# Message products behind the second half's transposes, and the first weights ahead of x group 3 in SyncE's queue

## The chip, the cores and the metric

The kernel runs on one Trainium2 chip, on all 8 of its cores, each with 4 of the 32 graphs. The cores do not talk to each other. The metric is the device time of the slowest core, in microseconds (us). Each core has five engines that run apart and wait on semaphores: TensorE (PE, with PEld for its weight loads), VectorE (DVE), ScalarE (ACT), GpSimd (POOL) and SyncE (SP), which here only issues DMAs.

## The reference

A layer norm and a ReLU, then one layer of a graph network on `h`, and a residual:

```
h = maximum(layernorm(x), 0)                      # x: 32 graphs x 256 nodes x 128 features
c1 = relu(bn1(conv1d(h^T, conv1_w)))              # kernel size 1: a 128x128 product
x_conv = relu(bn2(conv1d(c1, conv2_w, pad 8)) + h^T)   # 17 taps
s = h @ w_se.T + b_se                             # 3 coordinates per node
A = exp(-|s_n - s_m|^2) * adj
x_nmp = A @ relu(h @ w_msg.T + b_msg)
GRU gates r, z, n from [x_conv, x_nmp] and h
out = x + (1 - z) * n + z * h
```

All is float32; the large products are split into a high and a low part.

## The kernel before

A core has 1024 tokens in 8 tiles of 128 (`xt`), loaded in four groups of two tiles (`x_tok[0..3]`). Groups 0 and 1 are half 0 (tiles 0 to 3), groups 2 and 3 half 1 (tiles 4 to 7). Each engine's program is written by hand in order, and everything between engines goes by semaphores.

**Start.** SyncE issues x groups 0, 2 and 3, then `first_sb` (conv1's weights, the message weights, w_se and the vectors of batch norm and bias in one tensor of 160 KB), then `w2` (1088 KB) and `wg` (576 KB); behind a wait for `w2` come the mask and the residual. ScalarE issues x group 1 and the message bias. All SyncE loads stand in one queue.

**Normalisation.** For each group VectorE takes statistics (`norm_stats`, L364), for each half it makes moments (`norm_moments`, L370, L374). ScalarE makes the deviation (L234), VectorE its reciprocal (`norm_scale`, L378), and then VectorE normalises three tiles of the half (`norm_apply`, L382) while ScalarE does the fourth (`centre` L238, `scaled` L242). TensorE turns the four tiles over into one bank (`transpose_x`, L624), and ScalarE evacuates that bank through a ReLU into `h` (`h_evac`, L246).

**TensorE's order.** It keeps busy from the start with products of `ones` (`warm`, L615). Then transposes of half 0, the two products that put the message bias into banks 4 and 5 (`message_bias`, L632), conv1 of half 0 (`conv1(0)`, L629, which needs h of half 0 and `first_sb`), two message products of bank 4 (`messages(0, 0)`, L639), the transposes of half 1, two message products of bank 5 (`messages(1, 0)`), and conv1 of half 1 (`conv1(1)`), which needs h of half 1. Behind it stand the space coordinates (L648), the other message products, and the 17-tap convolution, the distances, the aggregation and the gates (L610, L605, L666), to the end.

**The affine chain.** VectorE reads the batch norm's vectors in `first_sb` (L460, L461), GpSimd takes a power (L218), VectorE finishes `scale_c` and `bias_c` (L467 to L474). ScalarE's evacuation of conv1 (`conv1_evac`, L250) waits for all six steps. VectorE splits h into `h_hi` and `h_lo` (L387, L391) behind it.

Of the kernel before, what the change touches and what calls it, by code (L numbers as in the profile page):

```python
# [11 lines left out]
HALF_TILES = TILES // 2  # L12
GROUP, GROUPS = 2, 4
MT = N_NODE // P
# [15 lines left out]

FEAT, FGROUP = 32, 3
EPS = 1e-5
WARM_UP, WARM_STATS, WARM_STD = 10, 1, 1
BANK = 512


# [16 lines left out]
def gnn_layer(nc, x_tok, x_chan, mask_t, first, bias_rows, w2, wg, out):  # L53
    f32, f32r = mybir.dt.float32, mybir.dt.float32r
    ALU, ACT, AX = mybir.AluOpType, mybir.ActivationFunctionType, mybir.AxisListType
    ctx = ExitStack()
    with ctx:
        def sb(name, shape, dt=f32):
            return ctx.enter_context(nc.sbuf_tensor(name, shape, dt))

        def sem(name):
            return ctx.enter_context(nc.semaphore(name))
# [3 lines left out]
        wse_sb, vcol = first_sb[:, 2 * P:2 * P + FEAT], first_sb[:, 2 * P + FEAT:FIRST]  # L66
# [11 lines left out]
        scale_c, bias_c, tmp_c = sb("scale_c", [P, 2]), sb("bias_c", [P, 6]), sb("tmp_c", [P, 2])  # L78
# [46 lines left out]
        tr_done, h_done, hh_done, hl_done, c1_mm, c1_act = (  # L125
            sem(n) for n in ("tr_done", "h_done", "hh_done", "hl_done", "c1_mm", "c1_act"))
# [23 lines left out]
        def halves(k):  # L150
            return slice(k * HALF, (k + 1) * HALF)

        def half_tiles(k):
            return slice(k * HALF_TILES, (k + 1) * HALF_TILES)
# [13 lines left out]
        def by_slot(x):  # L168
            return x.rearrange("p (b f n) -> p f b n", b=CORE_B, f=2)

        def slots(x):
            return x.rearrange("p (f b n) -> p f b n", f=2, b=CORE_B)
# [7 lines left out]
        def message_lot(q):  # L180
            return bank[B_MSG[q]][:].rearrange("p (t c) -> p t c", c=P)
# [5 lines left out]

        @block.sync
        def _(sp):
            for g in (0, 2, 3):  # L190
                at = slice(g * GROUP, (g + 1) * GROUP)
                sp.dma_start(xt[:, at], x_tok[g]).then_inc(s_x[g], 16)
            sp.dma_start(first_sb[:], first).then_inc(s_first, 16)
            sp.dma_start(w2_raw[:], w2).then_inc(s_w2, 16)
            sp.dma_start(wg_raw[:], wg).then_inc(s_wg, 16)
            sp.wait_ge(s_w2, 16)
            sp.dma_start(mask[:], mask_t).then_inc(s_mask, 16)
            sp.dma_start(res[:], x_chan).then_inc(s_res, 16)
            for p, (q, at) in enumerate(PARTS[:-1]):
                sp.wait_ge(y_done, p + 1)  # L200
                sp.dma_start(out[:, at], final[:, at]).then_inc(s_out[p], 16)
            for p in range(len(PARTS)):
                sp.wait_ge(s_out[p], 16)
# [156 lines left out]
        def _(dve):  # L360
            def norm_stats(g):
                dve.wait_ge(s_x[g], 16)
                for t in range(GROUP * g, GROUP * (g + 1)):
                    last = dve.bn_stats(stats[:, t], xt[:, t])  # L364
                last.then_inc(st_done, 1)

            def norm_moments(k):
                dve.wait_ge(st_done, 2 * k + 2)
                for t in range(HALF_TILES * k, HALF_TILES * (k + 1)):
                    last = dve.bn_aggr(moments[:, t], stats[:, t])  # L370
                last.then_inc(mom_done, 1)
                dve.wait_ge(mom_done, k + 1)
                at = half_tiles(k)
                dve.tensor_scalar(minus_mean[:, at], moments[:, at, 0:1], -1.0, None, ALU.mult).then_inc(mean_done, 1)  # L374

            def norm_scale(k):
                dve.wait_ge(std_done, k + 1)
                dve.reciprocal(rstd[:, half_tiles(k)], std[:, half_tiles(k)]).then_inc(rstd_done, 1)  # L378
                dve.wait_ge(rstd_done, k + 1)

            def norm_apply(t):
                dve.tensor_scalar(xt[:, t], xt[:, t], moments[:, t, 0:1], rstd[:, t], ALU.subtract, ALU.mult)\  # L382
                    .then_inc(xn_done, 1)

            def h_hi_part(k):
                dve.wait_ge(h_done, k + 1)
                dve.tensor_copy(slots(h_hi[:, halves(k)]), by_slot(h[:, halves(k)])).then_inc(hh_done, 1)  # L387

            def h_lo_part(k):
                dve.wait_ge(hh_done, k + 1)  # L390
                dve.tensor_tensor(slots(h_lo[:, halves(k)]), by_slot(h[:, halves(k)]), slots(h_hi[:, halves(k)].bitcast(f32)),  # L391
                                  ALU.subtract).then_inc(hl_done, 1)
# [59 lines left out]
            for t in (0, 1, 2):  # L452
# [3 lines left out]
                .then_inc(brow_set, 1)  # L456
            norm_stats(3)
            norm_moments(1)
            dve.wait_ge(s_first, 16)
            dve.tensor_scalar(tmp_c[:], vcol[:, V_V1:V_V2 + 1:4], EPS, None, ALU.add).then_inc(affine_chain, 1)  # L460
            dve.tensor_tensor(bias_c[:, 2:4], vcol[:, V_IR:V_IZ + 1], vcol[:, V_HR:V_HZ + 1], ALU.add)\  # L461
                .then_inc(affine_chain, 1)
            norm_scale(1)
            for t in (4, 5, 6):
                norm_apply(t)
            dve.wait_ge(scale_pow, 1)
            dve.tensor_tensor(scale_c[:], scale_c[:], vcol[:, V_G1:V_G2 + 1:4], ALU.mult).then_inc(affine_chain, 1)  # L467
            dve.tensor_copy(bias_c[:, 4:5], vcol[:, V_IN:V_IN + 1])
            dve.tensor_scalar(bias_c[:, 5:6], vcol[:, V_HN:V_HN + 1], 0.5, None, ALU.mult)
            dve.wait_ge(affine_chain, 3)  # L470
            dve.tensor_tensor(tmp_c[:], scale_c[:], vcol[:, V_M1:V_M2 + 1:4], ALU.mult).then_inc(affine_chain, 1)
            dve.tensor_scalar(bias_c[:, 2:4], bias_c[:, 2:4], 0.5, None, ALU.mult).then_inc(affine_chain, 1)
            dve.wait_ge(affine_chain, 5)
            dve.tensor_tensor(bias_c[:, 0:2], vcol[:, V_B1:V_B2 + 1:4], tmp_c[:], ALU.subtract).then_inc(affine_chain, 1)  # L474

            h_hi_part(0)
            h_lo_part(0)
            dve.wait_ge(pad_set, 1)
            dve.wait_ge(c1_act, 1)
# [118 lines left out]
        def _(pe):  # L598
# [14 lines left out]
            def warm(n):  # L613
                for _ in range(n):
                    pe.matmul(bank[B_WARM][:, 0:P], ones[:], ones[:], start=True, stop=True)  # L615

            def transpose_x(k):
                for q in range(HALF_TILES):
                    t = HALF_TILES * k + q
                    if q < HALF_TILES - 1:  # L620
                        pe.wait_ge(xn_done, (HALF_TILES - 1) * k + q + 1)
                    else:
                        pe.wait_ge(xa_done, k + 1)
                    last = pe.transpose(bank[B_TRANS[k]][:, q * P:(q + 1) * P], xt[:, t], ident[:])  # L624
                last.then_inc(tr_done, 1)

            def conv1(k):
                pe.wait_ge(h_done, k + 1)
                pe.matmul(bank[B_CONV1[k]][:], w1_sb, h[:, halves(k)], start=True, stop=True).then_inc(c1_mm, 1)  # L629

            def message_bias(q):
                pe.matmul(message_lot(q), minus_ones[:], minus_brow[:].unsqueeze(1).to_broadcast([P, HALF_TILES, P]),  # L632
                          start=True, stop=False)

            def messages(q, j):
                o = message_lot(q)
                for i in range(j, HALF_TILES, MT):
                    b = (HALF_TILES * q + i) // MT
                    last = pe.matmul(o[:, i], h[:, j * HALF + b * P:j * HALF + (b + 1) * P], wm_sb, start=False,  # L639
                                     stop=i == HALF_TILES - 1)  # L640
                if j == MT - 1:
                    last.then_inc(ms_mm, 1)
# [46 lines left out]
            pe.wait_ge(std_done, 1)  # L689
            warm(WARM_STD)  # L690
            pe.wait_ge(ident_set, 1)
            transpose_x(0)
            pe.wait_ge(minus_ones_set, 1)
            pe.wait_ge(brow_set, 1)
            for q in range(2):
                message_bias(q)
            pe.wait_ge(s_first, 16)
            conv1(0)
            messages(0, 0)
            transpose_x(1)  # L700
            messages(1, 0)
            conv1(1)
            space_points()
            for q in range(2):
                messages(q, 1)
# [119 lines left out]
```

## Time and profile before

| | us |
|---|---|
| median of 3 runs | 52.15 (51.9 to 52.22) |
| profiled execution | 51.88 |
| its span, slowest core (core 2) | 50.1 (49.6 to 50.1) |
| TensorE busy | 44.7 (89% of the span) |
| VectorE busy | 40.8 (81%) |
| ScalarE busy | 27.1 (54%) |
| GpSimd busy | 2.7 (5%) |

The span is from a core's first instruction to its last; the execution's time also holds what lies around it. A busy engine is not yet one that sets the time: what sets it is read from the chain that ended last and from the waits. Times in the rows are us from the span's start unless they are marked ns. What stands in brackets is the idle time ahead of an instruction and what ended it.

### The profile page before, as it was taken

To read this page: it belongs to the slowest core of one execution; us is meant where nothing else is said; L and a number is where in the kernel's file an instruction comes from. 1 tells how busy PE (TensorE), PEld (TensorE's weight loads), DVE (VectorE), ACT (ScalarE), POOL (GpSimd) and SP (SyncE) were. 2 spreads that over 40 slices of the span, in tenths; PEclk is the share of its full clock that TensorE was granted. 3 is DMA by queue.
4 is the path that set the end of the run, shared out by engine and by line. 5 is a ranking of instruction groups with operands and counts; after the bars stand their busy time and mean duration, and the time that the engine had idled before them with its cause. 6 is when DMAs were issued, how large, how long until landed. Compare 5 with 4: busy or idle time off the path is not lost.

```text
span 50.1 us, 792 instructions; the slowest of 8 cores (49.6 to 50.1 us)
## 1 busy us (share of the span) xinstructions
PE 44.7 (89%) x272; PEld 39.0 (78%) x272; DVE 40.8 (81%) x103; ACT 27.1 (54%) x50; POOL 2.7 (5%) x12
## 2 busy tenths in 40 slices
PE   1999997989999999999999999999999999999000
PEld 1999973833988888899987999988878889997000
DVE  2349995959999999999999999999991594899900
ACT  0643529095999994869953920048501905743400
POOL 4400009300000000000000000000000000000000
PEclk9999999999999999999999999999999999999999
DMA  0394999867998100000000000000000000000660
GB/s 0 102 263 63 301 341 345 277 225 132 386 376 324 52 0 0 13 0 0 0 0 0 7 0 0 0 0 0 13 0 0 0 0 0 0 0 0 210 203 6
DMA packets 2068, 4.56 MB, mean 91 GB/s; under 512 B 240, under 2 KB 1552, under 8 KB 1808
## 3 DMA queue, kind: packets, MB, share of 16 engines
q1 hardware_dynamic: 1728, 4.29, 27.9%
q10 hardware_dynamic: 336, 0.21, 1.3%
q8 instruction: 2, 0.03, 0.3%
q14 instruction: 2, 0.02, 0.2%
HBM read 3.98 MB, written 0.52 MB: 90 GB/s over the span
## 4 chain that ended last, share of the span: by engine, by line
PE 87%; ACT 4%; DVE 1%; issue 1%
PE bank L605 44%; PE bank L610 19%; PE bank L615 11%; PE bank L629 4%; PE bank L639 3%; ACT h L246 2%; PE bank L624 2%; PE bank L666 2%; ACT tz L288 1%; PE bank L648 1%; DVE final L431 1%; DVE ones L433 0%; DVE cand L425 0%
## 5 line engine op out<-in xcount | busy, mean ns | idle before, releaser
L615 PE MATMUL bank<-ones 128*128 128x128 f32 x24 | 5.5, 428 | 1.0 <-DVE ones L433 1.0
L615 PEld LDWEIGHTS bank<-ones 128*128 128x128 f32 x24 | 5.2, 331 | 1.0 <-DVE ones L433 1.0
L605 PE MATMUL bank<-xa_hi,wa_hi 128*128 128x256 f32 x14 | 4.0, 285 | 0.0
L605 PE MATMUL bank<-xa_lo,wa_hi 128*128 128x256 f32 x14 | 4.0, 285 | 0.0
L605 PE MATMUL bank<-xa_hi,wa_lo 128*128 128x256 f32 x14 | 4.0, 285 | 0.0
L610 PE MATMUL bank<-dif,w_sum 128*128 128x256 f32 x16 | 3.8, 379 | 0.0
L610 PE MATMUL bank<-mask,msg 128*128 128x256 f32 x16 | 3.6, 379 | 0.0
L259 ACT ACTIVATE xc_hi<-xc 128x512 fp32r<-128x512 f32 x2 | 1.3, 630 | 4.2 <-DVE xc L546 4.2
L605 PE MATMUL bank<-xb_hi,wb_hi 128*128 128x256 f32 x12 | 3.5, 293 | 0.0
L605 PE MATMUL bank<-xb_hi,wb_lo 128*128 128x256 f32 x12 | 3.4, 287 | 0.0
L605 PE MATMUL bank<-xb_lo,wb_hi 128*128 128x256 f32 x12 | 3.4, 286 | 0.0
L610 PEld LDWEIGHTS bank<-dif,w_sum 128*128 128x128 f32 x16 | 2.9, 189 | 0.4
L610 PEld LDWEIGHTS bank<-mask,msg 128*128 128x128 f32 x16 | 3.0, 190 | 0.4
L605 PE MATMUL bank<-h_hi,wg_hi 128*128 128x512 f32 (+1 forms) x8 | 3.1, 383 | 0.0
L364 DVE BATCH_NORM_STATS2 stats<-xt 128x6 f32<-128x128 f32 x8 | 1.8, 282 | 1.3 <-DMA xt<-x_tok 1.3
L276 ACT ACTIVATE tr<-bank,bias_c 128x512 f32<-128x512 f32 x2 | 1.4, 688 | 2.9 <-PE bank L605 2.9
L639 PEld LDWEIGHTS bank<-first_sb,h 128*128 128x128 f32 x16 | 2.1, 191 | 0.9 <-issue 0.9
L288 ACT ACTIVATE tz<-bank,bias_c 128x256 f32<-128x256 f32 (+1 forms) x5 | 2.0, 426 | 1.4 <-PE bank L605 1.4
L255 ACT ACTIVATE bank<-bank 128x512 f32<-128x512 f32 x4 | 2.1, 588 | 1.3 <-PE bank L666 1.3
L629 PE MATMUL bank<-h,first_sb 128*128 128x512 f32 x4 | 2.2, 637 | 0.6 <-ACT h L246 0.6
L605 PE MATMUL bank<-h_lo,wg_hi 128*128 128x512 f32 (+1 forms) x8 | 2.7, 337 | 0.0
L605 PE MATMUL bank<-h_hi,wg_lo 128*128 128x512 f32 (+1 forms) x8 | 2.7, 337 | 0.0
(131 smaller groups left out, 127.7 us busy)
## 6 DMA issues: line engine op xcount, KB each, us to landing
w_raw<-w SPq DMA_DIRECT2D x1, 1088.0 KB, 8.0
mask<-mask_t SPq DMA_DIRECT2D x1, 1024.0 KB, 6.2
wg_raw<-wg SPq DMA_DIRECT2D x1, 576.0 KB, 8.8
res<-x_chan SPq DMA_DIRECT2D x1, 512.0 KB, 7.1
xt<-x_tok SPq DMA_DIRECT2D x3, 128.0 KB, 2.8
out<-final SPq DMA_DIRECT2D x3, 128.0 KB, 2.0
first_sb<-first SPq DMA_DIRECT2D x1, 160.0 KB, 4.5
xt<-x_tok ACTq DMA_DIRECT2D x1, 128.0 KB, 2.7
```

The lines of the kernel that those rows point to most:

```text
L246: act.activation(h[:, halves(k)], bank[B_TRANS[k]][:], ACT.Relu).then_inc(h_done, 1)
L255: act.activation(bank[B_DIST[b]][:], bank[B_DIST[b]][:], ACT.Exp).then_inc(exp_done, 1)
L259: act.activation(xc_hi[:, halves(2 - c)], xc[:, halves(2 - c)], ACT.Relu).then_inc(xch_done, 1)
L276: act.activation(tr[:, halves(1 - c)], bank[B_R[c]][:], ACT.Tanh, bias=bias_c[:, 2:3], scale=0.5)\
L288: act.activation(tz[:, at], bank[B_Z[q]][:, start:start + at.stop - at.start], ACT.Tanh, bias=bias_c[:, 3:4], scale=0.5).then_inc(tz_act, 1)
L364: last = dve.bn_stats(stats[:, t], xt[:, t])
L605: last = pe.matmul(out_, w, x, start=first and q == 0, stop=last_ and q == len(pairs) - 1)
L610: last = pe.matmul(out_, w, x, start=q == 0, stop=q == len(terms) - 1)
L615: pe.matmul(bank[B_WARM][:, 0:P], ones[:], ones[:], start=True, stop=True)
L624: last = pe.transpose(bank[B_TRANS[k]][:, q * P:(q + 1) * P], xt[:, t], ident[:])
L629: pe.matmul(bank[B_CONV1[k]][:], w1_sb, h[:, halves(k)], start=True, stop=True).then_inc(c1_mm, 1)
L639: last = pe.matmul(o[:, i], h[:, j * HALF + b * P:j * HALF + (b + 1) * P], wm_sb, start=False, stop=i == HALF_TILES - 1)
```

## The change

Four pieces, all in the first 10 us of the program:

```
-            for g in (0, 2, 3):
+            def fetch_x(g):
                 at = slice(g * GROUP, (g + 1) * GROUP)
                 sp.dma_start(xt[:, at], x_tok[g]).then_inc(s_x[g], 16)
+
+            fetch_x(0)
+            fetch_x(2)
             sp.dma_start(first_sb[:], first).then_inc(s_first, 16)
+            fetch_x(3)
...
             norm_moments(1)
+            norm_scale(1)
+            norm_apply(4)
             dve.wait_ge(s_first, 16)
             dve.tensor_scalar(tmp_c[:], vcol[:, V_V1:V_V2 + 1:4], EPS, None, ALU.add).then_inc(affine_chain, 1)
             dve.tensor_tensor(bias_c[:, 2:4], vcol[:, V_IR:V_IZ + 1], vcol[:, V_HR:V_HZ + 1], ALU.add)\
                 .then_inc(affine_chain, 1)
-            norm_scale(1)
-            for t in (4, 5, 6):
-                norm_apply(t)
+            norm_apply(5)
+            norm_apply(6)
+            h_hi_part(0)
+            dve.tensor_copy(bias_c[:, 4:5], vcol[:, V_IN:V_IN + 1])
+            dve.tensor_scalar(bias_c[:, 5:6], vcol[:, V_HN:V_HN + 1], 0.5, None, ALU.mult)
             dve.wait_ge(scale_pow, 1)
...
-            h_hi_part(0)
             h_lo_part(0)
...
             for q in range(2):
                 message_bias(q)
+            warm(WARM_FIRST)
             pe.wait_ge(s_first, 16)
             conv1(0)
-            messages(0, 0)
-            transpose_x(1)
+
+            transpose_x(1, range(1))
+            messages(0, 0, range(MT))
+            transpose_x(1, range(1, HALF_TILES))
+            messages(0, 0, range(MT, HALF_TILES))
             messages(1, 0)
             conv1(1)
```

`WARM_FIRST` is 1; `transpose_x` and `messages` take the tiles that they are to do. Nothing else in the computation changes.

TensorE's order around conv1 of half 0 before, where bank1 takes the transposes of half 1 and bank4 and bank5 the messages:

```order
L632 MATMUL bank5<-minus_brow,minus_ones 128x512
L629 MATMUL bank2<-h,first_sb 128x512
L639 MATMUL bank4<-first_sb,h 128x128 x2
L624 MATMUL bank1<-ident,xt 128x128 x4
L639 MATMUL bank5<-first_sb,h 128x128 x2
L629 MATMUL bank3<-h,first_sb 128x512
```

The same place of TensorE's program in the changed kernel (its lines are 5 or 6 further down):

```order
L638 MATMUL bank5<-minus_brow,minus_ones 128x512
L620 MATMUL bank7<-ones 128x128
L635 MATMUL bank2<-h,first_sb 128x512
L629 MATMUL bank1<-ident,xt 128x128
L645 MATMUL bank4<-first_sb,h 128x128
L629 MATMUL bank1<-ident,xt 128x128 x3
L645 MATMUL bank4<-first_sb,h 128x128
L645 MATMUL bank5<-first_sb,h 128x128 x2
L635 MATMUL bank3<-h,first_sb 128x512
```

A product of `ones` is new ahead of conv1, the first transpose stands directly behind conv1, one message product behind that, and the other behind the last transpose.

VectorE's order from the statistics of group 3 to h_hi of half 0, before:

```order
L364 BN_STATS stats<-xt 128x6 x2
L370 BN_AGGR moments<-stats 128x2 x4
L374 TENSOR_SCALAR minus_mean<-moments 128x4
L460 TENSOR_SCALAR tmp_c<-first_sb 128x2
L461 TENSOR_TENSOR bias_c<-first_sb 128x2
L378 RECIPROCAL rstd<-std 128x4
L382 TENSOR_SCALAR xt<-xt,moments,rstd 128x128 x3
L467 TENSOR_TENSOR scale_c<-scale_c,first_sb 128x2
```

and in the changed kernel:

```order
L368 BN_STATS stats<-xt 128x6 x2
L374 BN_AGGR moments<-stats 128x2 x4
L378 TENSOR_SCALAR minus_mean<-moments 128x4
L382 RECIPROCAL rstd<-std 128x4
L386 TENSOR_SCALAR xt<-xt,moments,rstd 128x128
L466 TENSOR_SCALAR tmp_c<-first_sb 128x2
L467 TENSOR_TENSOR bias_c<-first_sb 128x2
L386 TENSOR_SCALAR xt<-xt,moments,rstd 128x128 x2
L391 CAST h_hi<-h 128x512
L472 COPY bias_c<-first_sb 128x1
L473 TENSOR_SCALAR bias_c<-first_sb 128x1
L475 TENSOR_TENSOR scale_c<-scale_c,first_sb 128x2
```

The reciprocal and the first normalised tile of half 1 now stand ahead of the two reads of `first_sb`, and h_hi ahead of the rest of the chain.

SyncE's queue before, from the start of the program:

```order
L192 DMA xt<-x_tok 128x256 x3
L193 DMA first_sb<-first 128x320
L194 DMA w_raw<-w 128x2176
L195 DMA wg_raw<-wg 128x1152
L197 DMA mask<-mask_t 128x2048
```

and in the changed kernel:

```order
L192 DMA xt<-x_tok 128x256 x2
L196 DMA first_sb<-first 128x320
L192 DMA xt<-x_tok 128x256
L198 DMA w_raw<-w 128x2176
L199 DMA wg_raw<-wg 128x1152
L201 DMA mask<-mask_t 128x2048
```

The third load of x and that of `first_sb` have changed places; all behind them stays.

## Rows read from the trace of the kernel before

**Rows 1.** Spans of the cores: span and granted clock of core 3.
```profile
core 3: 50.1 us, clock 1.000
```

**Rows 2.** Chain that ended last, core 2: start, length, what (us).
```profile
7.96 1.10 PE bank L629 x2
...
9.98 0.61 ACT h L246
...
10.63 1.12 PE bank L629 x2
...
46.31 0.64 ACT tz L288 x2
```

**Rows 3.** Timeline of core 2, TensorE: start, us, instruction.
```profile
8.90 0.61 PE L639 MATMUL bank<-first_sb,h 128*128 128x128 f32 x4
9.34 0.60 PE L624 MATMUL bank<-ident,xt 128*128 128x128 f32 x4
```

**Rows 4.** Timeline of core 3, TensorE: conv1 of half 0, of half 1 [idle before].
```profile
8.20 1.12 PE L629 MATMUL bank<-h,first_sb 128*128 128x512 f32 x2 [0.40 <-DMA first_sb<-first]
...
10.89 1.13 PE L629 MATMUL bank<-h,first_sb 128*128 128x512 f32 x2 [0.24 <-ACT h L246]
```

**Rows 5.** Timeline of SyncE's queue: issue of group 3, of first_sb.
```profile
1.62 0.42 SPq L192 DMA_DIRECT2D xt<-x_tok  x1
...
2.09 0.43 SPq L193 DMA_DIRECT2D first_sb<-first  x1
```

**Rows 6.** Stretches of core 3; last column: GB/s that its DMA moved.
```profile
3.00:3.50 0.50, 0.50 (x4) 0.50 (x4) 0.00 (x0) 0.14 (x1) 0.00 (x0) 1.00 1.28 367
...
4.00:4.50 0.50, 0.50 (x4) 0.50 (x4) 0.50 (x4) 0.00 (x0) 0.00 (x0) 1.00 0.17 54
```

**Rows 7.** DMA issues, us to landing: group 3 and first_sb, cores 3, then 2.
```profile
xt<-x_tok SPq DMA_DIRECT2D x1, 128.0 KB, 3.8
...
first_sb<-first SPq DMA_DIRECT2D x1, 160.0 KB, 6.1
...
xt<-x_tok SPq DMA_DIRECT2D x1, 128.0 KB, 4.4
...
first_sb<-first SPq DMA_DIRECT2D x1, 160.0 KB, 4.5
```

**Rows 8.** Timeline of core 3, VectorE.
```profile
5.83 0.86 DVE L382 TENSOR_SCALAR xt<-xt,moments,rstd 128x128 f32<-128x128 f32 x3
...
6.87 0.48 DVE L364 BATCH_NORM_STATS2 stats<-xt 128x6 f32<-128x128 f32 x2
7.38 0.38 DVE L370 BATCH_NORM_AGGREGATE moments<-stats 128x2 f32<-128x6 f32 x4
...
8.18 0.17 DVE L460 TENSOR_SCALAR tmp_c<-first_sb 128x2 f32<-128x2 f32 x1 [0.21 <-DMA first_sb<-first]
8.25 0.15 DVE L461 TENSOR_TENSOR bias_c<-first_sb 128x2 f32<-128x2 f32 x1
```

**Rows 9.** Timeline of core 3, ScalarE: h of half 0, deviation of half 1.
```profile
7.22 0.60 ACT L246 ACTIVATE h<-bank 128x512 f32<-128x512 f32 x1 [0.96 <-PE bank L624]
7.79 0.30 ACT L234 ACTIVATE std<-moments,eps 128x4 f32<-128x4 f32 x1
```

**Rows 10.** Timeline of core 2: ScalarE's deviation, VectorE's reciprocal and applies, half 1.
```profile
7.71 0.29 ACT L234 ACTIVATE std<-moments,eps 128x4 f32<-128x4 f32 x1
...
8.03 0.18 DVE L378 RECIPROCAL rstd<-std 128x4 f32<-128x4 f32 x1 [0.55 <-ACT std L234]
8.25 0.89 DVE L382 TENSOR_SCALAR xt<-xt,moments,rstd 128x128 f32<-128x128 f32 x3
```

**Rows 11.** Timeline of core 2, VectorE: the affine chain's second part, h_hi.
```profile
9.06 0.16 DVE L467 TENSOR_TENSOR scale_c<-scale_c,first_sb 128x2 f32<-128x2 f32 x1
...
9.61 0.42 DVE L387 CAST h_hi<-h 128x512 fp32r<-128x512 f32 x1
```

**Rows 12.** Line 624, core 2: ns min/median/max, first and last start.
```profile
L624 PE MATMUL bank<-ident,xt x8: 273/273/421, 6.3 to 9.7; 128*128 128x128 f32 x8
```

More of the change, by code:

```diff
@@ L32 @@
 EPS = 1e-5
-WARM_UP, WARM_STATS, WARM_STD = 10, 1, 1
+WARM_UP, WARM_STATS, WARM_STD, WARM_FIRST = 10, 1, 1, 1
 BANK = 512
@@ L462, in _ @@
                 .then_inc(affine_chain, 1)
-            norm_scale(1)
-            for t in (4, 5, 6):
-                norm_apply(t)
+            norm_apply(5)
[3 more added lines that the diff above has]
+            dve.tensor_scalar(bias_c[:, 5:6], vcol[:, V_HN:V_HN + 1], 0.5, None, ALU.mult)
             dve.wait_ge(scale_pow, 1)
             dve.tensor_tensor(scale_c[:], scale_c[:], vcol[:, V_G1:V_G2 + 1:4], ALU.mult).then_inc(affine_chain, 1)
-            dve.tensor_copy(bias_c[:, 4:5], vcol[:, V_IN:V_IN + 1])
-            dve.tensor_scalar(bias_c[:, 5:6], vcol[:, V_HN:V_HN + 1], 0.5, None, ALU.mult)
             dve.wait_ge(affine_chain, 3)
@@ L615, in warm, with transpose_x @@
                     pe.matmul(bank[B_WARM][:, 0:P], ones[:], ones[:], start=True, stop=True)
-            def transpose_x(k):
-                for q in range(HALF_TILES):
+            def transpose_x(k, tiles):
+                for q in tiles:
                     t = HALF_TILES * k + q
@@ L624, in transpose_x @@
                     last = pe.transpose(bank[B_TRANS[k]][:, q * P:(q + 1) * P], xt[:, t], ident[:])
-                last.then_inc(tr_done, 1)
+                if HALF_TILES - 1 in tiles:
+                    last.then_inc(tr_done, 1)
             def conv1(k):
@@ L633, in message_bias, with messages @@
                           start=True, stop=False)
-            def messages(q, j):
+            def messages(q, j, tiles=range(HALF_TILES)):
                 o = message_lot(q)
-                for i in range(j, HALF_TILES, MT):
+                for i in tiles[j::MT]:
                     b = (HALF_TILES * q + i) // MT
@@ L691, in _ @@
             pe.wait_ge(ident_set, 1)
-            transpose_x(0)
+            transpose_x(0, range(HALF_TILES))
             pe.wait_ge(minus_ones_set, 1)
```

## The prediction

> **What bounds the kernel now.** I read the spans of the cores first: core 3 is as slow as the profile's own core 2, 50.1 us [rows 1]. The profiled execution took 51.88 us, so 1.78 us lie around the span. The chain of what ended last comes next [rows 2]: it is TensorE nearly throughout. From the second conv1 (10.63) the chain stays on TensorE until ScalarE's last tanh at 46.31; directly ahead of that conv1 it leaves it for ScalarE's evacuation of h (9.98). So whatever moves the start of the second conv1 moves the end by as much, and the reader need look no further right than 11 us.
>
> Then the timelines of that stretch. In core 2 the half-1 transposes are issued from 9.34, behind two message products; h follows on ScalarE at 9.98, and conv1 of half 1 starts at 10.63 [rows 2, 3]. In core 3 conv1 of half 0 starts at 8.20, 0.40 us idle on first_sb, and conv1 of half 1 at 10.89, 0.24 us idle on h [rows 4]. Those two waits are all that can be won.
>
> Last, the queue of SyncE. x group 3 is issued at 1.62, first_sb at 2.09 [rows 5]. They land long after their bytes would need: in core 3 the core's DMA moves 367 GB/s from 3.0 to 3.5 us but only 54 from 4.0 to 4.5 [rows 6]. Group 3, third in the queue, lands 3.8 us (core 3) and 4.4 us (core 2) after its issue; first_sb, fourth, 6.1 and 4.5 us [rows 7]. So the third place lands at 5.42 us (core 3) and 6.02 (core 2), the fourth at 8.18 and 6.59, the latest and the earliest of the eight cores.
>
> **The change part by part.**
>
> *Messages behind the transposes.* Before, two message products stood between conv1(0) and the transposes, now one, and that behind the first transpose. Two of them hold the engine from 8.90 to 9.34 before the transposes start [rows 3], so one is 0.22 us. If the inputs are there, the transposes end 0.22 us earlier and h with them; the moved product runs where the engine sat idle (0.24 us [rows 4]). Gain 0.22 us in every core, conv1(1) at 10.41 in core 2.
>
> *The extra warm-up product.* It has the shape of a message product, 0.22 us. It stands in the gap ahead of conv1(0), 0.40 us in core 3 [rows 4], of which 0.16 is left when first_sb no longer holds conv1 up (0.24 less, below), so it costs between nothing and 0.06 us there, and I take nothing; without any gap it costs 0.22 us.
>
> *Small VectorE operations behind the first apply.* Two operations move from ahead of the reciprocal to between the first and second apply. Their starts are 0.07 us apart [rows 8], so applies 5 and 6 come 0.14 us later after apply 4. The transposes of tiles 5 and 6 then follow closer on VectorE; priced at 0.14 us in the sum. The affine chain for the batch norm now follows h_hi of half 0. Counted from the start of apply 4: applies and small operations 1.03 us, h_hi 0.42, and the chain's own part, 9.06 to 9.61 in core 2 and 0.1 to its last result, make 2.10 us [rows 11]. ScalarE takes 1.03 + 0.53 to reach h and 0.60 in it [rows 8, 9], 2.16 us, before it needs the result. So the chain is hidden by that evacuation, with 0.06 us to spare; without it its 0.42 us would fall on conv1's evacuation.
>
> *The queue.* This is the term that decides. first_sb goes from place four to place three and group 3 the other way; issues stay 0.47 us apart and the bytes up to and with the fourth place are the same sum (688 KB). So I take first_sb to land where group 3 did, at about 5.4 to 6.7 us, and group 3 where first_sb did: 8.18 us in core 3, 6.59 in core 2. What first_sb gives: core 3's conv1(0) no longer waits for it and starts when h is there: in core 2, where h of half 0 is as late and nothing else was waited for, that is at 7.96 [rows 2], 0.24 us earlier than 8.20. What group 3 costs is followed along its users. The trace of before has no late group 3, so its lower bound is no wait at all (group 3 lands before its statistics would start anyway, 6.87 in core 3 [rows 8]) and the upper bound is the fourth place as it stands. I take the upper one, because it is a place in a queue and not a property of the tensor: the group cannot pass the first_sb ahead of it, and the slow stretch behind 4 us [rows 6] lies there whoever stands in the place.
>
> Behind it every step has a row. Landing to statistics about 0 (first_sb at 8.18, its reader at 8.18). Statistics to moments 0.51 (6.87 to 7.38), moments to ScalarE's deviation 0.41 (7.38 to 7.79) [rows 8, 9]; deviation to reciprocal 0.32 (7.71 to 8.03) and on to apply 0.22 (8.03 to 8.25), both in core 2, where nothing else was waited for [rows 10]. Three applies 0.89, and the two small operations 0.14. Last apply to h on ScalarE 0.53 (half 0 in core 3: 5.83 + 0.86 = 6.69 to 7.22) [rows 8, 9]. h to conv1(1) 0.65 (9.98 to 10.63) [rows 2]. Sum: 0.51 + 0.41 + 0.32 + 0.22 + 0.89 + 0.14 + 0.53 + 0.65 = 3.67 us.
>
> So conv1(1) starts at the landing plus 3.67 us or at its own queue's 10.41, whichever is later. Core 3: 8.18 + 3.67 = 11.85 against 10.89, +0.96. Core 2: 6.59 + 3.67 = 10.26, so 10.41, −0.22. The slowest core is core 3: 50.1 + 0.96 = 51.06, and with the 1.78 around it 52.84 us. The median of the runs shown is 52.15, 0.27 above the profiled execution; by that it would be 53.11. I give the middle, 53.0.
>
> A rule of the Trainium skill speaks against this term. The row first: the fourth place lands at 8.18 us in core 3, 6.1 us behind its issue [rows 7], and the sum by it is 52.84. The skill's page "DMA: Bandwidth & Descriptors", section "Anatomy of one DMA — SWDGE (gpsimd) path", gives a transfer as about 2.0 us and its bytes at 436 GB/s. For 688 KB from the first issue that is an estimate of 4.3 us for the fourth place, and the sum by it would be the first rival's 51.66. The trace does not agree (6.59 us is its earliest), and the page's fit is for another issuing engine.
>
> **The rivals.**
>
> *In time: group 3 lands before its readers need it, and the change gains.* For it: at the 367 GB/s of [rows 6] the 128 KB of the group take 0.36 us; third place plus the issue gap of 0.47 and 0.16 MB at that rate (0.45) gives 5.42 + 0.92 = 6.34 in core 3 and 6.94 in core 2. Against it: the fourth place lands 1.8 us later than that in core 3 now [rows 7]. It decides at a landing of 10.41 − 3.67 = 6.74 us for the full gain, and of 10.89 − 3.67 = 7.22 us for no change in core 3. The full gain is core 2's 0.22 us, as core 2 is then the slowest: 51.66, or 51.93 from the median. With a landing near 7 it is 52.0. Chance 0.22 for both, 0.05 of it for a gain over 1%, which takes core 3's 0.24 + 0.22 and as much in core 2. The page of the Trainium skill cited above would have this rival.
>
> *The clock falls back.* TensorE now sits idle between conv1(0) and the first transpose and again ahead of conv1(1), together about 2 us in core 3. The granted clock reads full throughout, but a transpose takes 421 ns at 6.3 us and 273 later [rows 12], so the engine ran at the lower level until then. If it fell back to 1.2 GHz for about as long (5 us), half of that, 2.5 us, comes on top: 55.4 us. Against: the transposes behind the present gaps still take 273 ns, and the new gaps have work between them. Chance 0.04.
>
> *The late group costs less than all of it.* The fourth place is spread between 6.59 and 8.18 us, and the latest can fall to 7.7 in another execution: 11.37 in core 3, +0.48, 52.4 to 52.6. Chance 0.10. *More than that*, a landing above 8.4: 53.4 to 53.9, chance 0.08.
>
> **How the numbers follow.** The main case, 52.6 to 53.4 us, has 0.56. About 1% (0.52 us) is what a measurement of this kernel can tell from no change. Slower by over that: the main case, the later landing, the clock and half of the weaker one, 0.56 + 0.08 + 0.04 + 0.05 = 0.73. Faster by over 1%: 0.05. The rest, 0.22, within. The range takes in the gain of the first rival's milder half and the later landing: 51.9 to 53.6 us.
>
> **What would show it.** In the profile after: first_sb lands by 6.7 us and conv1(0) no longer names it as its releaser; the third landing of x is at 6.6 to 8.2 us; VectorE's second pair of statistics shows a wait on x_tok of 0.5 to 1.3 us in the slow cores; the first half-1 transpose waits on VectorE's apply; conv1(1) starts near 11.8 us in the slowest core and all behind it keeps its distance. Wrong if group 3 lands below 7.2 us in all cores, if another transfer takes the delay, or if conv1(1) moves and the end doesn't.

## Result and the profile after

| | before | changed |
|---|---|---|
| median of the runs, us | 52.18 | 53.24 (52.87 to 53.45) |
| ratio | | 1.0197, 95% interval 1.0155 to 1.0239 |
| profiled execution, us | 51.88 | 53.08 |
| span of the slowest core, us | 50.1 | 51.3 |

The change makes the kernel 2% slower, 1.06 us by the medians. Some executions of either kernel fall in a slower state, in which the cores of a die show a lower granted clock; ratios here and below are taken from the others alone. The chain that ended last in the changed kernel's core 3 (start, length, what) names the cause in its eighth piece, where before the chain began on TensorE [rows 2]:

```profile
1.63 0.42 SPq L196
...
2.10 6.36 DMA xt<-x_tok
...
8.48 0.50 DVE stats L368 x2
...
9.00 0.39 DVE moments L374 x4
...
9.41 0.30 ACT std L238
...
9.74 0.19 DVE rstd L382
...
12.13 1.12 PE bank L635 x2
...
47.81 0.64 ACT tz L292 x2
```

Group 3 is in flight until 8.46 us, and everything behind it follows with gaps of at most 0.04 us. Conv1 of half 1 (line 635 in the changed kernel) starts at 12.13; from there to the last tanh it takes 35.68 us, as before (10.63 to 46.31 in [rows 2]). So nothing was lost or won right of conv1.

Timeline of the changed kernel's core 3, first TensorE, which answers to [rows 4]:

```profile
8.42 1.10 PE L635 MATMUL bank<-h,first_sb 128*128 128x512 f32 x2
10.36 0.33 PE L629 MATMUL bank<-ident,xt 128*128 128x128 f32 x1 [0.84 <-DVE xt L386]
...
11.29 0.83 PE L645 MATMUL bank<-first_sb,h 128*128 128x128 f32 x6
12.13 1.12 PE L635 MATMUL bank<-h,first_sb 128*128 128x512 f32 x2
```

The wait on first_sb ahead of conv1 of half 0 is gone (0.40 us before), and a wait on VectorE's first apply has come ahead of the first half-1 transpose. Conv1 of half 0 itself does not start earlier (8.42 us against 8.20), as h of half 0 came later in this execution: it ends at 8.27, in [rows 9] at 7.82. VectorE's own row, which answers to [rows 8], says whom VectorE waited for:

```profile
8.48 0.49 DVE L368 BATCH_NORM_STATS2 stats<-xt 128x6 f32<-128x128 f32 x2 [1.07 <-DMA xt<-x_tok]
```

The landings of first_sb and of group 3 in core 3, which answer to [rows 7] (KB, us from issue to landing; issued at 1.63 and 2.10):

```profile
first_sb<-first SPq DMA_DIRECT2D x1, 160.0 KB, 5.1
...
xt<-x_tok SPq DMA_DIRECT2D x1, 128.0 KB, 6.4
```

The two have changed places in time as in the queue: first_sb at 6.7 us, group 3 at 8.46. The spans of three cores show that it isn't one core's mishap:

```profile
core 0: 50.1 us, clock 1.000
...
core 3: 51.3 us, clock 1.000
...
core 5: 51.2 us, clock 0.998
```

In core 5 group 3 lands 6.2 us behind its issue. In core 0 it takes 4.5 us (6.6 us of the span), VectorE does not wait for it, and the core's span is 50.1 us, that of the slowest core before.

### The profile page after: what moved, and what is told of

It reads as the page before. It is cut to its first block, busy times and chain, and to the rows that moved or that the text cites. A ratio compares the mean times of both kernels' runs of the same rounds, so it can differ in the third digit from the quotient of the medians.

```text
span 51.3 us, 796 instructions; the slowest of 8 cores (50.0 to 51.3 us)
## 1 busy us (share of the span) xinstructions
PE 45.3 (88%) x274; PEld 38.5 (75%) x274; DVE 40.9 (80%) x103; ACT 27.3 (53%) x50; POOL 2.5 (5%) x12
## 2 busy tenths in 40 slices
DMA packets 2068, 4.56 MB, mean 89 GB/s; under 512 B 240, under 2 KB 1552, under 8 KB 1808
## 4 chain that ended last, share of the span: by engine, by line
PE 73%; DMA 12%; DVE 4%; SPq 2%; ACT 2%; issue 1%
PE bank L610 43%; PE bank L615 19%; DMA xt<-x_tok 12%; PE bank L645 4%; PE bank L635 2%; PE bank L672 2%; PE bank L629 2%; SPq L192 2%; ACT tz L292 1%; PE bank L654 1%; DVE stats L368 1%; DVE final L435 1%; SPq L196 1%; DVE moments L374 1%; DVE xt L386 1%
## 5 line engine op out<-in xcount | busy, mean ns | idle before, releaser
L629 PE MATMUL bank<-ident,xt 128*128 128x128 f32 x8 | 1.9, 311 | 1.2 <-DVE xt L386 1.2
L629 PEld LDWEIGHTS bank<-ident,xt 128*128 128x128 f32 x8 | 1.0, 140 | 2.5 <-DVE xt L386 1.7
L610 PEld LDWEIGHTS bank<-xa_hi,wa_hi 128*128 128x128 f32 x14 | 2.6, 188 | 0.1
```

Of the source, the lines that this page charges most:

```text
L610: last = pe.matmul(out_, w, x, start=first and q == 0, stop=last_ and q == len(pairs) - 1)
```

## Experiments

**Which part of the change costs.** Three kernels ran on one chip beside the kernel before.

The queue edit alone, on the kernel before:

```
-            for g in (0, 2, 3):
...
+            fetch_x(0)
+            fetch_x(2)
             sp.dma_start(first_sb[:], first).then_inc(s_first, 16)
+            fetch_x(3)
```

> The kernel before with the queue edit alone (first_sb third, x group 3 fourth), TensorE and VectorE in their old order. If the fourth place is what costs: group 3 lands at 6.6 to 8.5 us, conv1 of half 1 starts 3.53 us behind the latest landing (3.67 less the 0.14 us of small VectorE operations, which now lie ahead of the reciprocal), and the time is 52.9 to 53.1 us, +0.7 to +1.0 on the kernel before. If instead the new order on the engines costs the time: no change, 52.1 to 52.3 us.

Measured: 52.88 us against 52.14, ratio 1.014 (1.010 to 1.0181). VectorE's statistics and then TensorE's conv1 of half 1 in its core 5:

```profile
8.41 0.49 DVE L368 BATCH_NORM_STATS2 stats<-xt 128x6 f32<-128x128 f32 x2 [1.29 <-DMA xt<-x_tok]
```
```profile
11.93 1.12 PE L633 MATMUL bank<-h,first_sb 128*128 128x512 f32 x2 [0.24 <-ACT h L250]
```

They lie 3.52 us apart, against the 3.53 expected. The queue edit alone makes 0.74 us of the loss. Beside the changed kernel's 1.06 us this leaves 0.3, of which 0.14 are the two small VectorE operations that the late group now waits behind; the rest is within what two such comparisons can differ by (their intervals overlap).

All the rest without the queue edit: the changed kernel with

```
             fetch_x(0)
             fetch_x(2)
-            sp.dma_start(first_sb[:], first).then_inc(s_first, 16)
             fetch_x(3)
+            sp.dma_start(first_sb[:], first).then_inc(s_first, 16)
```

(written as the loop of the kernel before).

> The changed kernel with the old queue order (x group 3 third, first_sb fourth); all edits on TensorE and VectorE stay. If the queue is what costs: group 3 lands at 5.4 to 6.7 us, conv1 of half 1 is 0.15 to 0.35 us earlier than before, and the time is 51.8 to 52.1 us, slightly under the kernel before. If the engine edits cost: above 52.5 us.

Measured: 52.05 us against 52.14, ratio 0.9979 (0.9948 to 1.001); a second time:

> The changed kernel with the old queue order once more, since its gain was within the interval (0.9979, from 0.9948 to 1.001). If the step on TensorE gives the priced 0.22 us: 0.996. If it gives nothing: 1.000.

52.10 against 52.16, ratio 0.9976 (0.9944 to 1.0009). Each interval just reaches 1; the two agree, and together they speak for a gain of a little over 0.1 us. The mean span of the eight cores, over the executions that enter the ratios, says the same: 49.91 us against 50.05, and 49.88 against 50.07. So the edits on TensorE and VectorE cost nothing by themselves, and without the queue edit there is no loss.

The order of messages and transposes alone, on the kernel before:

```
...
-            messages(0, 0)
-            transpose_x(1)
+            transpose_x(1, range(1))
+            messages(0, 0, range(MT))
+            transpose_x(1, range(1, HALF_TILES))
+            messages(0, 0, range(MT, HALF_TILES))
```

> The kernel before with one edit alone: one message product moved behind the transposes of half 1 and one behind the first of them; no extra warm-up product, old VectorE order, old queue. Expected by the priced gain of one message product: conv1 of half 1 starts 0.22 us earlier in every core, 51.9 to 52.0 us. Rival: the products wait on VectorE's third apply, and nothing is gained.

Measured: 52.15 against 52.14, ratio 0.9992 (0.9968 to 1.0015). Its core 0 shows the step itself at work:

```profile
8.11 1.10 PE L630 MATMUL bank<-h,first_sb 128*128 128x512 f32 x2 [0.31 <-ACT h L246]
...
10.55 0.70 PE L630 MATMUL bank<-h,first_sb 128*128 128x512 f32 x1
```

Conv1 of half 0 and of half 1 start 2.44 us apart, in the kernel before's core 2 it was 2.67 [rows 2]. Seven of the eight cores show this (2.44 to 2.47 us; before, 2.66 to 2.70); in core 3 VectorE waited for group 3 and it is 2.77. Yet the time did not fall by 0.22 us: the interval leaves room for 0.17 at most. A wait for first_sb elsewhere does not explain it. The slowest core of this execution, core 5, waits 0.64 us for first_sb and has the gain all the same:

```profile
8.49 1.13 PE bank L630 x2
...
10.96 1.13 PE bank L630 x2
```

That is 2.47 us. Its first_sb landed at 8.45 us, though, and the latest in the trace of the kernel before landed at 8.18, which hides the gain in a comparison of these two traces. Over all twelve executions the mean span of the eight cores is 49.97 us against 50.05, so the average core did not gain 0.2 us either. Where the rest of the 0.22 us goes is open.

**Why the fourth place is late.** The changed kernel with the two loads behind group 3 held back until it has landed:

```
             fetch_x(3)
+            sp.wait_ge(s_x[3], 16)
             sp.dma_start(w2_raw[:], w2).then_inc(s_w2, 16)
             sp.dma_start(wg_raw[:], wg).then_inc(s_wg, 16)
```

> The changed kernel, but the loads of w2 and wg are issued only when x group 3 has landed, so nothing stands behind group 3 in the queue. It tells why the fourth place is late. If the load behind it is the cause: group 3 lands by about 6 us in all cores and VectorE's wait for it is gone. If the slow stretch behind 4 us comes whatever stands behind: group 3 lands at 6.6 to 8.5 us as now. The time itself gets worse either way, since w2 comes 2 us or more later: 53 to 56 us.

Measured: group 3 lands 4.3 or 4.4 us behind its issue in seven cores, 3.3 in the eighth, so at 6.5 us or earlier. Core 3:

```profile
xt<-x_tok SPq DMA_DIRECT2D x1, 128.0 KB, 4.4
```

The same load in the same place took 6.4 us above. The time got worse, ratio 1.0323 (1.0272 to 1.0374), as TensorE then waits 1.0 to 1.6 us for w2's tap sums in five cores; in core 3:

```profile
PE bank L616 <- DVE w_sum L403: 1.2, 1, 1.2
```

About 2 us of the lateness in the slow cores is thus the work of the large loads that are issued behind; the other part, 4.3 us for 128 KB with nothing behind, stays. As all eight cores held their loads back at once, this does not tell a core's own queue from the traffic of all cores together.

Two of the experiments below have first_sb in the third place with w2 directly behind it, where the changed kernel has group 3 in between. There first_sb takes 4.6 to 6.1 us (group 3 behind w2) and 4.4 to 6.6 us (group 3 on ScalarE's queue), in the changed kernel 4.4 to 5.1. The slowest of them, in core 5 of the second:

```profile
first_sb<-first SPq DMA_DIRECT2D x1, 160.0 KB, 6.6
```

So the third place is as late as the fourth once w2 stands directly behind it. By these landings it is the large load right behind that makes a place slow, and not its number.

**How a late group 3 is paid.** Group 3 one place further back, behind w2:

```
-            fetch_x(3)
             sp.dma_start(w2_raw[:], w2).then_inc(s_w2, 16)
+            fetch_x(3)
             sp.dma_start(wg_raw[:], wg).then_inc(s_wg, 16)
```

> The changed kernel with x group 3 one place further back, behind w2's 1088 KB. It measures the rate at which a late group 3 is paid. If the chain is as worked out: conv1 of half 1 starts 3.67 us behind the latest landing, which should be near w2's, 11.0 to 11.6 us, and the time is landing + 3.67 + 39.15 + 1.8, 55.5 to 56.3 us. If part of the delay is absorbed later in TensorE's queue: clearly less. If TensorE's clock fell back in the wait of 5 us ahead of it: the first products behind it take 421 ns in place of 273, and the time is above 57 us.

Measured: 58.72 us, 2.4 us above the upper end of what the chain alone gives. The landing is where it was expected, 11.58 us in core 3, but conv1 of half 1 starts 4.72 us behind it, at 16.30 in the chain. The stretches of that core (length, busy us of PE, PEld, DVE, ACT and POOL, then the granted clock, DMA share, GB/s) show why:

```profile
12.00:13.00 1.00, 0.00 (x0) 0.00 (x0) 0.77 (x7) 0.46 (x2) 0.00 (x0) 0.87 0.58 176
13.00:14.00 1.00, 0.52 (x3) 0.52 (x4) 0.96 (x7) 0.55 (x2) 0.34 (x1) 0.50 0.84 344
...
19.00:20.00 1.00, 1.00 (x10) 1.00 (x7) 1.00 (x3) 0.49 (x2) 0.00 (x0) 0.72 0.03 8
20.00:21.00 1.00, 1.00 (x8) 0.92 (x7) 1.00 (x3) 1.00 (x3) 0.00 (x0) 1.00 0.00 0
```

TensorE had been idle for 4.84 us; its granted clock falls from full to one half (2.4 to 1.2 GHz) between 12 and 13 us, stays there with the engine busy, and is back at full by 20. The chain from the first half-1 transpose to the products behind the messages:

```profile
13.48 0.47 PE bank L629
...
20.39 6.08 PE bank L615 x28
```

That is 6.91 us, where the changed kernel's chain takes 4.56 (10.36 to 14.92). To test it, the wait was filled:

```
             conv1(0)
+            warm(20)
             transpose_x(1, range(1))
```

> The kernel with x group 3 behind w2, as in x3_last, plus 20 warm-up products between conv1 of half 0 and the first half-1 transpose, which fill some 4.4 us of TensorE's wait of 4.8 us. It asks why x3_last cost 2.4 us more than its late landing. If TensorE's clock fell back in the wait: the products behind it take 273 ns again, conv1 of half 1 starts 3.67 us behind the landing and the time is 55.8 to 56.6 us. If something else behind the late group costs (VectorE, later loads): still about 58.7 us.

Measured: 56.51 us; this set of runs gave no ratio against the kernel before. The pieces of its slowest core's chain, and a stretch of that core:

```profile
9.33 4.46 PE bank L620 x40
...
13.81 0.33 PE bank L629
...
15.59 1.13 PE bank L635 x2
...
18.37 6.08 PE bank L615 x28
```
```profile
13.00:14.00 1.00, 0.98 (x10) 0.79 (x9) 0.80 (x6) 0.88 (x3) 0.01 (x1) 1.00 0.00 0
```

The granted clock stays full, the statistics start at 11.94 in that core and conv1 at 15.59, 3.65 us later, and the stretch from the first transpose is 4.56 us again, 2.35 less than without the dummy products. The landings differ between the two executions, so the fairest comparison is from the start of the statistics to the end of the span: 45.2 us without the dummy products (core 3), 43.0 with them (core 7), 42.8 in the changed kernel (core 3). The 2.4 us beyond the chain were the clock.

**Out of the queue.** Group 3 on ScalarE's queue, behind group 1 and the 16 KB of the message bias:

```
-            fetch_x(3)
...
             act.dma_start(brow[0:FEAT], bias_rows).then_inc(s_row, 16)
+            act.dma_start(xt[:, 3 * GROUP:4 * GROUP], x_tok[3]).then_inc(s_x[3], 16)
```

> The changed kernel with x group 3 issued on ScalarE's queue, third there behind x group 1 and the 16 KB of the message bias, at about 1.65 us (as on SyncE's before); first_sb stays third on SyncE's. If the place in a queue is what made group 3 late: it lands at 4.5 to 6.0 us, VectorE never waits for it, first_sb lands by 6.7, and the time is 51.8 to 52.1 us. If the bytes ahead of it in all queues together set it: 6.6 to 8.5 us as in the changed kernel, 53 us.

Measured: the ratio is 1.0772 (1.0725 to 1.0818), and neither expectation held. Landings of first_sb and of group 3 in core 4, issued at 1.63 and 1.65:

```profile
first_sb<-first SPq DMA_DIRECT2D x1, 160.0 KB, 5.0
xt<-x_tok ACTq DMA_DIRECT2D x1, 128.0 KB, 7.9
```

Over the eight cores group 3 takes 4.6 to 8.1 us, over 6.4 in seven of them. In core 4 it lands at 9.5 us, a microsecond behind the worst of the changed kernel, and TensorE, idle for 2.74 us, falls to the lower clock:

```profile
11.41 0.33 PE L629 MATMUL bank<-ident,xt 128*128 128x128 f32 x1 [2.74 <-DVE xt L386]
```
```profile
11.00:12.00 1.00, 0.58 (x4) 0.50 (x4) 0.99 (x6) 0.48 (x2) 0.41 (x1) 1.00 0.71 135
12.00:13.00 1.00, 1.00 (x6) 0.93 (x6) 0.93 (x8) 0.20 (x1) 0.99 (x3) 0.51 0.70 279
```

With first_sb on ScalarE's queue in its stead and group 3 third on SyncE's, the other went late:

> The changed kernel with first_sb on ScalarE's queue behind x group 1 and the message bias, and x group 3 third on SyncE's. Both land at 5 to 6.7 us if the place decides, and neither VectorE nor TensorE waits for them: 51.8 to 52.1 us, the same as with group 3 on ScalarE's queue.

Measured: ratio 1.044 (1.0414 to 1.0467); first_sb, issued third on ScalarE's queue, lands 6.5 to 9.3 us later, and conv1 of half 0 waits for it in seven cores. Landing and wait in core 4, then the same wait in cores 5 and 3:

```profile
first_sb<-first ACTq DMA_DIRECT2D x1, 160.0 KB, 9.3
```
```profile
10.97 2.07 PE L635 MATMUL bank<-h,first_sb 128*128 128x512 f32 x2 [2.93 <-DMA first_sb<-first]
...
9.46 1.85 PE L635 MATMUL bank<-h,first_sb 128*128 128x512 f32 x2 [1.80 <-DMA first_sb<-first]
...
10.52 1.13 PE L635 MATMUL bank<-h,first_sb 128*128 128x512 f32 x2 [2.15 <-DMA first_sb<-first]
```

In cores 4 and 5 conv1 takes nearly twice as long as in core 3, and the granted clock is 0.50 behind the wait; in core 3 it stays at 1.00 although TensorE was idle for longer than in core 5.

So in nearly all cores a small load in the second queue comes later than in the fourth place of the first, once the first queue has large loads in it. The Trainium skill's page "DMA: Bandwidth & Descriptors", section "Queues, rings and completion order", says that each DMA engine takes its queues in turn, a packet at a time. That would let packets of w2 in between those of the small load, which in SyncE's queue stand ahead of all of w2. The landings agree with it, but no run here held w2 back with a load on ScalarE's queue, so this cause is argued only.

**A version that beats both?** Old queue order, and w2 and wg held until x group 2 has landed, to free the fourth place from the load behind it:

```
             fetch_x(3)
             sp.dma_start(first_sb[:], first).then_inc(s_first, 16)
+            sp.wait_ge(s_x[2], 16)
             sp.dma_start(w2_raw[:], w2).then_inc(s_w2, 16)
```

> The changed kernel with the old queue order (x group 3 third, first_sb fourth) and w2 and wg issued only when x group 2 has landed, at about 4 us. With less load behind it, first_sb lands at 6.0 to 6.8 us in all cores instead of 6.6 to 8.4, and TensorE does not wait for it. w2 lands 0.5 to 1.5 us later than 10.6 to 12.0; the tap sums need it at about 12.2. If it is in time: 51.7 to 52.0 us; if not, 52.2 to 53.2 us.

Measured: 52.39 against 52.22, ratio 1.0025 (0.9997 to 1.0052). first_sb lands 4.3 to 4.9 us behind its issue in all cores, by 7.0 us, and TensorE nowhere waits for it. But w2 is late: VectorE's tap sums in core 4 start at 13.09, and TensorE waits for them:

```profile
13.09 1.29 DVE L403 TENSOR_TENSOR w_sum<-w_raw 128x512 f32<-128x512 f32 x2 [1.37 <-DMA w_raw<-w]
```
```profile
PE bank L616 <- DVE w_sum L403: 0.9, 1, 0.9
```

The same with `s_x[0]` in place of `s_x[2]`:

> The changed kernel with the old queue order and w2 and wg issued only when x group 0 has landed (3.2 to 3.9 us), less late than behind group 2. Expected: first_sb at 6.5 to 7.3 us, w2 0.3 to 0.5 us earlier than behind group 2, that is 12.0 to 12.6 us, so TensorE waits for the tap sums in fewer cores: 51.9 to 52.2 us. If w2's landing does not follow its issue: as behind group 2, 52.4 us.

It gave no ratio (52.35 to 54.39 us beside 52.23 to 53.41 and one at 242.56 for the kernel before), so it was repeated:

> w2 and wg issued when x group 0 has landed, once more, since the kernel before itself was unsteady beside it. Expected as before: 51.9 to 52.2 us; if TensorE still waits for the tap sums in some cores, 52.3 to 52.5 us.

Measured: 52.10 against 52.16, ratio 0.9984 (0.9957 to 1.0011). No core waits for the tap sums, and none for first_sb in the profile, and still nothing is won that can be measured. No version was found that beats the kernel before by more than the 0.1 us or so of the old queue order with the new order on the engines.

## Where the prediction held, and where not

**The queue.** The deciding term held: first_sb landed at 6.7 us in core 3, group 3 at 8.46. The forecast was 8.18; core 2's, at 2.1 + 4.6 = 6.7 us, was forecast at 6.59. That it was core 3 again is luck; that the latest core landed near the forecast is not. In the six profiled executions that issue first_sb or group 3 fourth and w2 directly behind it, the latest core has that load at 8.2 to 8.5 us. It is core 3 twice, core 5 twice, core 1 and core 7, and the 8.18 of the trace before is the lowest of the six: the forecast took one sample of the latest landing, and a low one. The reason given for the term held in part only. The load in the fourth place is late whichever of the two it is. But "The slow stretch lies there whoever stands in the place" left out what stands behind: with w2 and wg held back the same place lands 2 us earlier in the slow cores, and the third place is as slow when w2 is directly behind it.

**The chain behind it.** 3.67 us was the sum, and 12.13 − 8.46 = 3.67 us is what the changed kernel shows in core 3. The affine chain, hidden "with 0.06 us to spare", ends at 12.06 us (11.90 + 0.16) and ScalarE is free of h at 12.08; that step was as close as priced. The extra warm-up product cost nothing, as taken: conv1 of half 0 starts 0.14 or 0.15 us behind the end of h in all cores of the changed kernel, 0.14 in core 2 before.

**The sum.** 11.85 was forecast for conv1 of half 1 in the slowest core, and it was 12.13, since the landing was 0.28 us later. With it 53.08 us for the profiled execution against 52.84. The median, 53.24, lies 0.24 above the stated 53.0. Two of the signs ran past their bounds on the same account: a landing of up to 8.46 us against 8.2, waits of VectorE for group 3 of 0.2 to 1.5 us against 0.5 to 1.3. What first_sb gives, a start of conv1 of half 0 at 7.96 in core 3, did not show in this trace (8.42), as h of half 0 was later; behind a late group 3 that start does not matter.

**Messages behind the transposes.** Priced at 0.22 us in every core. The way from conv1 to conv1 is shorter by about that in seven of eight cores when the step stands alone, but the time moved by a ratio of 0.9992 (0.9968 to 1.0015). The step that was wrong is "Gain 0.22 us in every core" taken as a gain in time. With the small VectorE operations in their new place even the way is not shorter by as much: in cores 0 and 2 of the changed kernel, where group 3 was early, it is 2.56 us against the 2.44 of the step alone, so the other edits, most likely these operations, take back about half. The prediction had them in the sum for the late group and left them out of core 2's 10.41. None of this touched the forecast, as the late group covers it.

**The first rival.** Group 3 landed before its readers needed it in cores 0 and 2 alone, at 6.6 and 6.7 us. As the time is that of the slowest core, the rival failed. Its 51.66 to 51.93 us rest on the 0.22 us above, which no run here turned into time.

**The clock.** This rival stayed out in the changed kernel: 0.84 us of idleness in core 3 and 1.28 in core 5, with full clock behind. It came true in three experiments, behind waits of 1.80 to 4.84 us, and for group 3 behind w2 the branch of the expectation that names it held (above 57 us). Its price there was 2.4 us, near the 2.5 that the prediction put on it.

## What to carry to other kernels

A load's landing is read from where it stands in the queue and from what is queued behind, not from its bytes alone: before two loads are swapped, take the landing of the place, and add the time of the chain that hangs on each. The weights that TensorE "waits for" here cost 0.24 us late, and the input that looked early had 3.67 us of normalising, transposing and evacuating behind it. A wait that delays TensorE by a microsecond cost that microsecond; of the waits from 1.8 us on most cost the clock as well, 2.4 us behind the one of 4.84 us, and there dummy products in the wait gave it back.

## What was not expected of the hardware

- A small load third in ScalarE's queue, issued at 1.65 us, landed 4.6 to 8.1 us later (group 3) and 6.5 to 9.3 (first_sb), when SyncE's queue held 1.7 MB behind its own small loads; third or fourth in SyncE's queue, comparable loads took 3.3 to 6.6 us.
- Loads queued behind a load delay it: 4.3 to 4.4 us with none behind in seven of eight cores, 4.5 to 6.4 us with 1.7 MB behind.
- The length of a wait alone does not say whether TensorE's clock is lost. The granted clock fell to one half around idle stretches of 1.80 and 2.93 us (cores 5 and 4 with first_sb on ScalarE's queue) and of 2.63 and 2.74 us (cores 6 and 4 with group 3 there), but not around ones of 2.10 and 2.15 us (cores 0 and 3 of the former), nor of 0.70 to 1.44 us. It was back at full after several microseconds of work.
